# Trainium2, 8 cores: the first FFN projection of a sequence block as one level of Strassen's method, with 4 KB buffers

## The chip, the cores and the metric

The kernel runs on the 8 cores of one Trainium2 chip. Each core computes 2048 of the 16384 tokens with the whole of every weight, and the cores exchange nothing. A time is the device time of the slowest core in microseconds (us).

## What is computed

```python
# x: 16384 tokens x 2048; LN: (x - mean) / sqrt(var + 1e-5)
state = butterfly(u @ W_b_rank @ W_b_state)         # 2048 -> 64 -> 256
y = state @ W_c_rank @ W_c_model + D_vec * u        # 256 -> 64 -> 2048
x = LN(u + y)
def bit_linear(x, w, b):
    # x in whole steps of its row's largest magnitude / 127,
    # w in {-1, 0, 1} times the mean of |w| over the whole matrix
    return x_dq @ w_dq.T + b
h = silu(bit_linear(x, gate_w, gate_b)) * bit_linear(x, val_w, val_b)  # 8192
x = LN(x + bit_linear(h, out_w, out_b))             # 8192 -> 2048
```

The scale of a weight matrix is the mean magnitude of all its 16.8 million elements, so each of the three float32 matrices (67.1 MB) is read twice by every core: once for the sum, once to be rounded.

## The kernel before

**First stage** (L544 to L627 on TensorE): 16 tiles of 128 tokens. `rank`, `state` and `model` compute u plus the attention part in float32 (for u itself, matmuls with a diagonal matrix `dgm`, L591); ScalarE and VectorE normalise and round; `turn` transposes into `X` (bf16, 64 KB a partition, all 2048 tokens). At the same time `sum_gw` (L1128) sums the gate weights' magnitudes, four 1 MB tiles for each token tile.

**First projection**: 128 jobs in the list `JOBS`, each one tile of 128 FFN rows of the gate or the value matrix against all 2048 tokens: 64 matmuls of 128x512 (L672) into one of two PSUM sets of 2048 columns, `pA` and `pB`. A weight tile (8 KB a partition, ring `wst` of 4) is scaled and rounded by ScalarE (`round_w`, L1155) and clipped to {-1, 0, 1} by VectorE (`clip_w`, L849). VectorE takes a job from PSUM times `srow`; a gate gets SiLU on ScalarE (L1209), a value job is combined with its gate (L930), stored to `h_scr`, and its magnitude's maximum kept in `hmax` (ScalarE L1231, VectorE L890). The first 28 gate tiles go to memory (`sg_scr`) and come back later, since the value matrix can be rounded only after its own sum: those loads (`vst`, L1236) lie in jobs 0 to 26. From job 28 the out matrix is summed (L1160), from job 78 it is rounded (L1168), clipped (L859) and turned into the seven sums of a Strassen step by VectorE (`combine_ow`, L868), and stored (`oq_scr`).

**Second projection**: already one level of Strassen's method: 4 groups of 512 tokens, 7 products of 128 matmuls each (L708). h is loaded back (`hs`, 512 KB a load), scaled (L1006) and rounded (L1192). Then come the residual, the norm and the output.

Every load and store of the first two stages is issued by SyncE in one order written out by hand; an issue that waits holds up those behind it. Semaphores tie the engines: `v_wq` (weights clipped) and `v_ev` (PSUM set free) are what TensorE waits for.

Of the kernel before, what the change touches and what calls it, by code (L numbers as in the profile page):

```python
# [11 lines left out]
I32 = mybir.dt.int32  # L12
# [23 lines left out]
NWS = 4  # L36
NWQ = 4
# [9 lines left out]


JOBS = [(G_, i) for i in range(NA)]
for _k in range(NA):  # L50
    JOBS += [(G_, NA + _k), (V_, NA + _k), (V_, _k)]
for _i in range(2 * NA, NH):
    JOBS += [(G_, _i), (V_, _i)]
VORDER = [i for m, i in JOBS if m == V_]
VAL_AT = [[] for _ in range(NJ)]
for _q in range(NH):
    VAL_AT[_q * (NVA - 1) // NH].append(_q)
OWS = NA
OWQ = OWS + 50
OW_AT = [[] for _ in range(NJ + 1)]  # L60
for _q in range(NH):
    OW_AT[OWS + _q * 49 // NH].append(_q)
    OW_AT[OWQ + _q * (NJ - 5 - OWQ) // NH].append(NH + _q)
# [4 lines left out]
B11, B21, T2, T1, T3, B22, T4, B12 = range(8)  # L68
# [3 lines left out]
PRODUCTS = ["A11", "A12", "S2", "S1", "S3", "S4", "A22"]  # L72
NPR = len(PRODUCTS)
# [59 lines left out]

def build_program(debug=False):
# [6 lines left out]
    ut_h = dram_in("ut", [NU, 2, 128, 8 * UT])  # L141
# [17 lines left out]
    sg_scr = nc.dram_tensor("sg_scr", [NA, 128, TOK], F32, kind=scr_kind).ap()  # L159
    h_scr = nc.dram_tensor("h_scr", [NH, 128, TOK], F32, kind=scr_kind).ap()  # L160
# [12 lines left out]
    acc_w = [keep("acc_g", [128, NH]), keep("acc_v", [128, NH])]  # L173
    acc_o = keep("acc_o", [128, NH])
# [5 lines left out]
    junk = keep("junk", [128, 2048], BF16)  # L180
    wst = [keep("wst%d" % i, [128, DM]) for i in range(NWS)]
    os_ = [keep("os%d" % i, [128, DM]) for i in range(2)]
    park = keep("park", [128, TOK])
    habs = keep("habs", [128, TOK])

# [3 lines left out]

    def shared(name, shape, dt=F32):  # L190
        return p12.enter_context(nc.sbuf_tensor(name, shape, dt))

    X = shared("X", [128, NK, TOK], BF16)
    srow = shared("srow", [128, TOK])

    ph1 = contextlib.ExitStack()

    def first(name, shape, dt=F32):
        return ph1.enter_context(nc.sbuf_tensor(name, shape, dt))

# [1156 lines left out]
```

## Time and profile before

| | |
|---|---|
| timed runs | 3081.22 and 3160.54 us, median 3120.88 us |
| the profiled execution | 3079.39 us |
| its span on the slowest core (7) | 3077.9 us; other cores 3049.3 to 3072.0 us |
| first stage, by the first matmul of L672 | 0 to 372.9 us |
| first projection, to the last matmul of L672 | 372.9 to 2173.7 us |
| second projection and output | 2173.7 to 3077.9 us |
| TensorE busy | 94% of the span |
| VectorE, ScalarE, GpSimd busy | 47%, 41%, 2% |
| moved by DMA | 809.9 MB, mean 263 GB/s |

The profile is one execution seen by the hardware profiler on its slowest core; its time is the span and 1.5 us around it. Engine names in it: PE is TensorE, PEld its weight loads, DVE VectorE, ACT ScalarE, POOL GpSimd, SP SyncE.

### The profile page before, as it was taken

Reading aid. Unit: us, or ns where it says so; the run is one execution under the profiler, and the core shown is the slowest. Engines: PE = TensorE matmul, PEld = TensorE weight load, DVE = VectorE, ACT = ScalarE, POOL = GpSimd, SP = SyncE. Lnnn points to the kernel's source line nnn. Section 1 sums busy time; section 2 is a strip of 40 time slices with the busy share of each in tenths; the row PEclk is TensorE's granted clock in tenths of the full one; section 3 lists DMA queues with packets and bytes.
Section 4 is the critical chain, followed back from the end, with each engine's and each line's share of the span. In section 5 each row is a group of like instructions: output and inputs, shape, how many; then the busy total and the mean of one; then the engine's idle time right before and its main releaser. Section 6 shows DMA issues by size and latency. Waiting matters only on the chain.

```text
span 3077.9 us, 33275 instructions; the slowest of 8 cores (3049.3 to 3077.9 us)
## 1 busy us (share of the span) xinstructions
PE 2886.6 (94%) x13004; PEld 1344.9 (44%) x13004; DVE 1441.9 (47%) x1178; ACT 1264.1 (41%) x1126; POOL 72.5 (2%) x20
## 2 busy tenths in 40 slices
PE   7899699998999999999999999999779889989998
PEld 4555344443444444444444444444334334434443
DVE  3444422222354444545588778886544635335101
ACT  3666465666444445444344444454323322122101
POOL 0222100000000000000000000000000000000000
PEclk7777599999999999999999999999889989999999
DMA  7999699999677777777698888995879898687654
GB/s 254 315 318 301 214 289 316 323 335 313 224 248 247 254 255 249 262 246 246 206 322 286 292 274 289 310 297 183 249 246 264 240 297 269 216 276 237 222 188 150
DMA packets 238666, 809.88 MB, mean 263 GB/s; under 512 B 14128, under 2 KB 129136, under 8 KB 166128
## 3 DMA queue, kind: packets, MB, share of 16 engines
q1 hardware_dynamic: 203696, 740.65, 73.4%
q10 hardware_dynamic: 34816, 67.12, 7.1%
q8 instruction: 104, 1.70, 0.2%
q14 instruction: 50, 0.41, 0.1%
HBM read 648.33 MB, written 159.38 MB: 262 GB/s over the span
## 4 chain that ended last, share of the span: by engine, by line
PE 63%; DMA 22%; DVE 6%; issue 3%; DVEq 3%; ACT 2%; SPq 1%; POOL 0%; ACTq 0%; POOLq 0%
PE pA L672 18%; PE pB L672 18%; PE pB L708 10%; PE pA L708 10%; DMA park<-sg_scr 4%; DMA hb<-vw 4%; DMA os<-ow 3%; DMA os<-oq_scr 2%; PE pA L591 2%; PE pA L587 2%; DMA sg_scr<-park 2%; DMA sg_scr<-sg 2%; DMA wst<-h_scr 2%; DMA wst<-gw 2%; DVEq L872 1%
## 5 line engine op out<-in xcount | busy, mean ns | idle before, releaser
L672 PE MATMUL pA<-X,wq 128*128 128x512 bf16 x4096 | 896.1, 379 | 12.1 <-DVE sg L915 6.3
L672 PE MATMUL pB<-X,wq 128*128 128x512 bf16 x4096 | 900.0, 381 | 7.7 <-DVE sg L915 7.0
L672 PEld LDWEIGHTS pA<-X,wq 128*128 128x128 bf16 x4096 | 400.7, 98 | 497.6 <-issue 17.2
L672 PEld LDWEIGHTS pB<-X,wq 128*128 128x128 bf16 x4096 | 401.7, 98 | 494.8 <-issue 15.7
L708 PE MATMUL pB<-os,hq 128*128 128x512 fp8e4 x1216 | 280.0, 391 | 42.3 <-ACT hq L1192 21.5
L1192 ACT ACTIVATE hq<-wst 128x512 f16<-128x512 int32 x256 | 146.8, 621 | 386.8 <-DVE wst L1006 383.7
L708 PE MATMUL pA<-os,hq 128*128 128x512 fp8e4 x1184 | 272.2, 391 | 25.3 <-DMA os<-oq_scr 13.2
L1231 ACT ACTIVATE habs<-hb 128x2048 f32<-128x2048 f32 x63 | 120.2, 1908 | 398.1 <-DVE hmax L890 216.9
L1155 ACT ACTIVATE wst<-wst,cols 128x2048 int32<-128x2048 f32 x128 | 254.1, 1987 | 19.6 <-DVEq L830 17.7
L1006 DVE TENSOR_TENSOR wst<-wst,park 128x1024 int32<-128x1024 f32 x128 | 154.9, 1223 | 216.3 <-DMA wst<-h_scr 215.0
L1168 ACT ACTIVATE os<-os,cols 128x2048 int32<-128x2048 f32 x64 | 128.0, 2002 | 265.2 <-DMA os<-ow 265.2
L708 PEld LDWEIGHTS pB<-os,hq 128*128 128x128 f16 x1216 | 121.1, 100 | 197.3 <-issue 63.4
L708 PEld LDWEIGHTS pA<-os,hq 128*128 128x128 f16 x1184 | 117.6, 100 | 176.6 <-issue 46.4
L915 DVE TENSOR_TENSOR sg<-pA,srow 128x2048 f32<-128x2048 f32 x36 | 82.4, 2289 | 219.3 <-PE pA L672 111.6
L868 DVE TENSOR_TENSOR oqb<-oqb 128x1024 fp8e4<-128x1024 fp8e4 x128 | 154.0, 1224 | 7.7
L849 DVE TENSOR_SCALAR wq<-wst 128x2048 bf16<-128x2048 int32 x128 | 156.0, 1219 | 1.1 <-ACT wst L1155 1.0
L921 DVE TENSOR_TENSOR hb<-pB,srow 128x2048 f32<-128x2048 f32 x35 | 80.1, 2288 | 156.5 <-PE pB L672 156.0
L708 PE MATMUL pA<-owb,hq 128*128 128x512 fp8e4 x608 | 136.9, 384 | 9.5 <-DMA owb<-oq_scr 8.3
L1209 ACT ACTIVATE sg<-sg,gbc,cols 128x2048 f32<-128x2048 f32 x50 | 104.5, 2091 | 97.9 <-DVE sg L915 97.9
L890 DVE TENSOR_TENSOR hmax<-hmax,habs 128x2048 f32<-128x2048 f32 x63 | 143.8, 2282 | 0.0
L1128 ACT ACTIVATE wst<-wst 128x2048 f32<-128x2048 f32 x60 | 114.1, 1903 | 69.9 <-DMA wst<-gw 69.9
L708 PE MATMUL pB<-owb,hq 128*128 128x512 fp8e4 x576 | 127.6, 379 | 5.4 <-ACT hq L1192 2.9
(138 smaller groups left out, 1845.6 us busy)
## 6 DMA issues: line engine op xcount, KB each, us to landing
os<-ow SPq DMA_DIRECT2D x128, 1024.0 KB, 10.5
wst<-gw SPq DMA_DIRECT2D x124, 1024.0 KB, 12.5
os<-oq_scr SPq DMA_DIRECT2D x75, 1024.0 KB, 7.4
wst<-vw SPq DMA_DIRECT2D x64, 1024.0 KB, 9.1
h_scr<-hb SPq DMA_DIRECT2D x64, 1024.0 KB, 10.8
wst<-h_scr ACTq DMA_DIRECT2D x128, 512.0 KB, 8.1
owb<-oq_scr SPq DMA_DIRECT2D x37, 1024.0 KB, 8.0
os<-vw SPq DMA_DIRECT2D x32, 1024.0 KB, 17.3
```

What stands on the lines that cost most here:

```text
L672: mm = e.matmul(ps[:, n * 512:(n + 1) * 512], wq[j % NWQ][:, k, :], X[:, k, n * 512:(n + 1) * 512], start=(k == 0), stop=(k == NK - 1))
L708: mm = e.matmul(ps[:, at:at + 512], a[:, kt, t * 128:(t + 1) * 128], owb[w % NOW][:, k, n * 512:(n + 1) * 512], start=fresh and kt == 0, s ...
L849: e.tensor_scalar(wq[j % NWQ][:, :, :].rearrange("p k h -> p (k h)"), wst[j % NWS][:, :].bitcast(I32), 1.0, -1.0, ALU.min, ALU.max).then_i ...
L868: return e.tensor_tensor(oqb[b % 2][:, out, :], oqb[b % 2][:, x, :], oqb[b % 2][:, y, :], ALU.subtract, saturate=False)
L890: e.tensor_tensor(hmax[:, :], hmax[:, :], habs[:, :], ALU.max).then_inc(v_max, 1)
L1006: e.tensor_tensor(hs[r % NHS].bitcast(I32), hs[r % NHS], shrow[:, g * 512:(g + 1) * 512].unsqueeze(1) .to_broadcast([128, 2, 512]), ALU.mu ...
L1128: e.activation(x[:, :] if j < NH - NWS else junk[:, :], x[:, :], AF.Abs, accum_out=acc_w[0][:, j:j + 1]).then_inc(a_abs, 1)
L1155: e.activation(wst[j % NWS][:, :].bitcast(I32), wst[j % NWS][:, :], AF.Identity, scale=col(inv)).then_inc(a_wq, 1)
L1168: e.activation(os_[n % 2][:, :].bitcast(I32), os_[n % 2][:, :], AF.Identity, scale=col(C_TOI)).then_inc(a_oq, 1)
L1192: op = e.activation(hq[HOME[g]["A%d%d" % (n + 1, half)]][:, 2 * i:2 * i + 2, :], x[:, :, n * 256:(n + 1) * 256], AF.Copy)
L1209: e.activation(sg[b][:, :], sg[b][:, :], AF.Silu, bias=gbc[:, i:i + 1], scale=col(C_TG)).then_inc(a_silu, 1)
L1231: e.activation(habs[:, :], hb[v % 2][:, :], AF.Abs).then_inc(a_habs, 1)
```

## The change

A pair of FFN tiles (256 rows) is split into halves of rows and of the model dimension, `X` into halves of the model dimension and of the tokens. The Winograd form of Strassen's step then needs 7 products of 16 matmuls (8 contraction tiles, two column blocks of 512) for what took 8. There are 64 pairs in the list `PAIRS`: 16 gate pairs whose results are stored, 16 gate and 16 value pairs in turn, and 16 value pairs whose gates are loaded again. `X` becomes seven pieces in float16 (112 KB a partition), filled in the first stage by `put` (for every second token tile four subtractions more). Per pair:

- VectorE: four clips of 1024 columns, three sums of weight pieces, one addition of PSUM into a buffer, one in PSUM, four scalings; for a value pair four gated products and four maxima. GpSimd: the fourth weight sum (`sum_4`), and the scaling of one quarter (`scale_22`).
- ScalarE: four roundings, copies `fork` (PSUM to PSUM), `keep_u2` and `keep_m5` (PSUM to buffer), four SiLU or magnitudes.
- PSUM is four quarters of 1024 columns: `pR`, `pQ` and two `P` that alternate by pairs.

All loads and stores become 4 KB a partition (512 KB): one ring of 7 slots holds the weights of every purpose in one order (`STREAM`), and eight buffers of 4 KB hold results. The sums of the value matrix lie in pairs 0 to 14 (8 or 9 half tiles a pair, three of them on VectorE), those of the out matrix in pairs 15 to 28, its rounding in pairs 30 to 46 (8 half tiles beside a gate pair, 7 beside a value pair). The four differences of the out matrix's Strassen step move from VectorE to GpSimd, their destination has one buffer in place of two, and a block is stored in two parts (`store_oqa`, `store_oqb`).

In the first stage the matmuls with `dgm` become float32 transposes, and VectorE scales u beforehand (`scale_u`); `rank` works on 128 tokens at a time; 24 half tiles of the gate matrix are summed ahead of tile 0, 6 with every token tile, 8 after the last. The last pair orders its products so that the second token half ends last. The second projection keeps its products; its weights and h lie in other buffers.

```diff
-JOBS = [(G_, i) for i in range(NA)]
-for _k in range(NA):
-    JOBS += [(G_, NA + _k), (V_, NA + _k), (V_, _k)]
...
+NG1 = 16
+PAIRS = [(G_, i) for i in range(NG1)]
+for _i in range(NG1, NH // 2):
+    PAIRS += [(G_, _i), (V_, _i)]
+NV0 = len(PAIRS)
+PAIRS += [(V_, _i) for _i in range(NG1)]
...
+VS_N, OS_N = NG1 - 1, 14
+N_TV = NG1 - 1
+OS0 = NG1 - 1
+N_TO = OS0 + OS_N
+OQ0, OQ1 = N_TO + 1, NV0 - 1
...
+    X = p12.enter_context(nc.sbuf_tensor("X", [128, 7, 8, 8, 128], F16))
+    wq = p12.enter_context(nc.sbuf_tensor("wq", [128, 9 * 1024], F16))
...
+        def columns(piece, w, dst, n, fresh, between=None):
+
+            for k in range(8):
...
+                mm = e.matmul(dst[:, n * 512:(n + 1) * 512],
+                              w[:, k * 128:(k + 1) * 128],
+                              X[:, piece, 4 * n:4 * n + 4, k, :],
+                              start=fresh and k == 0, stop=(k == 7),
+                              skip_group_check=not fresh)
...
+        for n in range(LAST):
+            P = pP(n)
+            e.wait_ge(v_s2, n + 1)
+            e.wait_ge(a_fork, n + 1)
+            product(T2, ws2, P, False).then_inc(p_m6, 1)
+            e.wait_ge(v_s1, n + 1)
+            if n == 0:
                 e.wait_ge(a_z, NT)
             else:
...
+                e.wait_ge(v_q, 3 * n - 1)
+            product(T1, ws1, pQ, True).then_inc(p_m5, 1)
+            e.wait_ge(v_wc, 4 * n + 4)
+            product(B21, w12(n), pR, False).then_inc(p_m2, 1)
+            e.wait_ge(a_u2, n + 1)
+            e.wait_ge(v_s3, n + 1)
+            product(T3, w21(n), P, False).then_inc(p_m7, 1)
...
+            e.wait_ge(v_wc, 4 * n + 5)
+            product(B11, w11(n + 1), pP(n + 1), True).then_inc(p_m1, 1)
+            e.wait_ge(a_m5, n + 1)
+            e.wait_ge(g_s4, n + 1)
+            product(B22, ws4, pQ, False).then_inc(p_m3, 1)
+            e.wait_ge(v_c22, n + 1)
+            product(T4, w22(n), P, False).then_inc(p_m4, 1)
...
+            if q % 4 == 0 and b >= 2:
+                e.wait_ge(g_u3, b - 1)
+            if q % 4 in (1, 2) and b >= 1:
+                e.wait_ge(st_oqa, 16 * b)
+            if q % 4 == 2 and b >= 1:
+                e.wait_ge(g_u2, b)
+            if q % 4 == 3 and b >= 1:
+                e.wait_ge(st_oqb, 16 * b)
...
+        for n in range(NPAIR):
+            sum_4(n)
+            if n >= 1:
+                combine(X_ACT[n - 1][7])
+            for k in range(5):
+                combine(X_ACT[n][k])
+            scale_22(n)
+            for k in range(5, 7):
+                combine(X_ACT[n][k])
```

New functions that these call:

```python
def take_12(n):                      # VectorE
    ...
    e.tensor_tensor(pQ, pQ, buf(home(n, Q12)), ALU.add)
    e.drain()
    scaled(n, Q12, pQ, ALL)
    if is_value(n):
        gated(n, Q12, ALL).then_inc(v_h, 1)

def combine(items):                  # GpSimd, b = block, q = half tile
    ...
        if q % 4 == 1:
            ...
            minus(b, U1, O12, O11).then_inc(g_u1, 1)
        if q % 4 == 2:
            minus(b, U3, O22, O12).then_inc(g_u3, 1)
            ...
            minus(b, U2, O22, U1).then_inc(g_u2, 1)
        if q % 4 == 3:
            ...
            minus(b, U4, O21, U2).then_inc(g_ot, 1)
```

## Rows read from the trace of the kernel before

**Rows 1.** Profile page, parts 1 and 2: busy time by engine, the span in 40 slices.

```profile
PE 2886.6 (94%) x13004; PEld 1344.9 (44%) x13004; DVE 1441.9 (47%) x1178; ACT 1264.1 (41%) x1126; POOL 72.5 (2%) x20
...
PEclk7777599999999999999999999999889989999999
...
GB/s 254 315 318 301 214 289 316 323 335 313 224 248 247 254 255 249 262 246 246 206 322 286 292 274 289 310 297 183 249 246 264 240 297 269 216 276 237 222 188 150
```

**Rows 2.** Windows of the three stages: busy us (instructions) by engine, clock, DMA share, GB/s.

```profile
0.00:373.00 373.00, 301.34 (x1193) 183.36 (x1194) 151.96 (x236) 202.26 (x228) 72.50 (x20) 0.72 0.87 280
373.00:2174.00 1801.00, 1778.07 (x8204) 804.09 (x8202) 956.40 (x596) 871.74 (x577) 0.00 (x0) 0.99 0.82 273
2174.00:3078.00 904.00, 807.20 (x3608) 357.48 (x3608) 333.53 (x348) 190.08 (x322) 0.00 (x0) 0.95 0.76 237
```

**Rows 3.** Chain that ended last, first stage and start of the second: start, us, what.

```profile
105.36 2.00 PE pA L587 x2
107.36 2.00 PE pA L591 x8
...
123.31 7.23 PE pB L564 x32
130.54 1.05 PE pA L587 x2
131.59 1.09 PE pA L591 x8
...
372.86 15.62 PE pA L672 x64
...
402.29 13.81 PE pA L672 x64
```

**Rows 4.** Windows inside the first two stages, columns as in Rows 2.

```profile
100.00:300.00 200.00, 180.55 (x740) 110.15 (x740) 84.69 (x111) 123.03 (x141) 45.20 (x10) 0.74 0.99 319
450.00:750.00 300.00, 295.90 (x1369) 133.35 (x1368) 70.39 (x41) 184.10 (x145) 0.00 (x0) 1.00 0.99 325
800.00:1500.00 700.00, 698.96 (x3241) 317.06 (x3240) 327.44 (x172) 318.54 (x228) 0.00 (x0) 1.00 0.72 247
1550.00:2120.00 570.00, 560.78 (x2583) 253.12 (x2581) 456.33 (x305) 270.03 (x139) 0.00 (x0) 0.99 0.90 293
```

**Rows 5.** Two windows of the last stage, columns as in Rows 2.

```profile
2230.00:2240.00 10.00, 7.59 (x24) 2.53 (x24) 3.31 (x3) 3.44 (x6) 0.00 (x0) 0.68 1.03 331
2700.00:2750.00 50.00, 34.64 (x148) 14.53 (x146) 14.57 (x14) 11.47 (x20) 0.00 (x0) 0.92 0.99 319
```

**Rows 6.** Groups of instructions by line and shape: busy us, mean ns of one, idle time before.

```profile
L1155 ACT ACTIVATE wst<-wst,cols 128x2048 int32<-128x2048 f32 x128 | 254.1, 1987 | 19.6 <-DVEq L830 17.7 <-DVEq L838 1.9
L849 DVE TENSOR_SCALAR wq<-wst 128x2048 bf16<-128x2048 int32 x128 | 156.0, 1219 | 1.1 <-ACT wst L1155 1.0
...
L890 DVE TENSOR_TENSOR hmax<-hmax,habs 128x2048 f32<-128x2048 f32 x63 | 143.8, 2282 | 0.0
...
L930 DVE SCALAR_TENSOR_TENSOR hb<-hb,vbc,sg 128x2048 f32<-128x2048 f32 x35 | 82.3, 2351 | 3.6 <-issue 0.4
...
L1025 DVE TENSOR_TENSOR hq<-hq 128x2048 f16<-128x2048 f16 x64 | 78.4, 1225 | 6.6 <-issue 0.9
...
L1043 DVE SCALAR_TENSOR_TENSOR wst<-pB,cols,wst 128x1024 f32<-128x1024 f32 x16 | 20.1, 1282 | 79.5 <-PE pB L708 76.5 <-DMA wst<-x_scr 2.8 <-issue 0.2
...
L1277 POOL TENSOR_TENSOR park<-park,obb 128x2048 f32<-128x2048 f32 x8 | 36.2, 4520 | 188.9 <-DVE gbx L788 188.9
...
L956 DVE TENSOR_TENSOR hb<-pB,srow 128x512 f32<-128x512 f32 x4 | 2.7, 683 | 0.0
...
L1225 ACT ACTIVATE habs<-hb 128x512 f32<-128x512 f32 x4 | 2.5, 626 | 7.8 <-DVE hb L961 7.8
```

**Rows 7.** View of the DMA issues: bytes, KB each, median us to landing.

```profile
h_scr<-hb SPq DMA_DIRECT2D x64, 1024.0 KB, 10.8
...
oq_scr<-oqb SPq DMA_DIRECT2D x32, 896.0 KB, 6.3
```

More of the change, by code:

```diff
@@ new lines, with share, weights, spread @@
+Q11, Q22, Q12, Q21 = range(4)
+B11, B21, B22, T1, T4, T2, T3 = range(7)
+VS_N, OS_N = NG1 - 1, 14
[3 more added lines that the diff above has]
+OQ0, OQ1 = N_TO + 1, NV0 - 1
+def share(total, weights, i):
+    w = [sum(weights[:k]) for k in range(len(weights) + 1)]
+    return range(w[i] * total // w[-1], w[i + 1] * total // w[-1])
+def weights(first, last, gate, value):
+    return [gate if PAIRS[n][0] == G_ else value for n in range(first, last)]
+NGAP = 8
+def spread(items):
+    return [[x for i, x in enumerate(items) if i * NGAP // len(items) == k]
+            for k in range(NGAP)]
@@ new lines @@
+X_ACT = [spread([]) for _ in range(NPAIR)]
+X_DVE = [[] for _ in range(NPAIR)]
+for _n in range(VS_N):
+    _h = list(share(NHALF, [1] * VS_N, _n))
+    X_DVE[_n] = [("vs", _q) for _q in _h[-3:]]
+    X_ACT[_n] = spread([("vs", _q) for _q in _h[:-3]])
+for _n in range(OS0, N_TO):
+    _h = list(share(NHALF, weights(OS0, N_TO, 10, 8), _n - OS0))
+    _d = 2 if PAIRS[_n][0] == G_ and _n > OS0 else 0
+    X_DVE[_n] = [("os", _q) for _q in _h[len(_h) - _d:]]
+    X_ACT[_n] = spread([("os", _q) for _q in _h[:len(_h) - _d]])
@@ new lines @@
+for _n in range(OQ0, OQ1):
+    X_ACT[_n] = spread([("oq", _q) for _q in
+                        share(NHALF, weights(OQ0, OQ1, 8, 7), _n - OQ0)])
+W_AFTER = {0: 0, 2: 1, 3: 2, 4: 3}
+STREAM = [("gs", _j) for _j in range(NHALF)]
+FROM = []
+for _n in range(NPAIR):
+    FROM.append(len(STREAM))
+    for _k in range(NGAP):
+        STREAM += X_ACT[_n][_k]
+        if _k in W_AFTER and _n + 1 < NPAIR:
+            STREAM.append(("w", 4 * (_n + 1) + W_AFTER[_k]))
+FROM.append(len(STREAM))
+AT = {_x: _m for _m, _x in enumerate(STREAM)}
@@ new lines, in clip_ows, with total @@
+        def clip_ows(items):
+            for what, q in items:
+                if what == "oq":
+                    if q == 0:
+                        e.drain()
+                    clip_ow(q)
+        def total(base, acc, sums, count, done):
+            e.wait_ge(sums, count)
+            e.drain()
+            e.tensor_reduce(col(base), acc[:, :], AX.X, ALU.add
+                            ).then_inc(done, 1)
+        for k in range(3):
+            clip_w(0, k)
+        sum_1(0)
+        clip_w(0, 3)
@@ L1058, in mean_z, with norm @@
                                    ).then_inc(v_mean, 1)
-        def norm(g, half):
-            for t in range(2 * half, 2 * half + 2):
+        def norm(g, part):
+            for t in range(2 * part, 2 * part + 2):
                 s = 4 * g + t
@@ L1085, in dve @@
         scales(4, NT, pset[1])
-        for step in FIRST[6:10]:
+        for step in FIRST[10:14]:
             make(step)
@@ L1255, in act @@
         seen = 32
-        for r in range(1, seen):
+        for r in range(3, seen):
             round_h(r)
```

1588 lines of the change are left out of this document (982 added, 606 removed).

## Prediction

> **What bounds the kernel now.** I began with the page: TensorE is busy for 94% of the span, the other engines for less than half [rows 1]. The average hides three stages with different limits, so the windows come next [rows 2]. In the first stage TensorE's clock is granted at 0.72 and the DMA engines are busy for 0.87 of it; between 100 and 300 us their share is 0.99 at 319 GB/s [rows 4]. The chain comes to the same step of a fourth tile 79.5 us later (130.54 and 210.06 [rows 3]), so a token tile takes 19.9 us; it moves 6.3 MB (4.2 of gate weights, 1.05 of u, 1.05 stored): that is the rate of the DMA engines, 316 GB/s. In the second stage the chain is one unbroken row of 13.81 us jobs, 64 matmuls of 0.2158 us [rows 3]: 128 x 13.81 = 1768 us of the 1801 us. TensorE bounds it. The lost 33 us lie where the DMA share is near 1 or VectorE waits for a DMA: 450 to 750 us runs at 325 GB/s with TensorE losing 4 us in 300, and 1550 to 2120 us at 293 GB/s with 9 us lost; between them, at 247 GB/s, nothing is lost [rows 4]. In the last stage 3584 matmuls of the same length make 773 us of 904.
>
> **The sum, step by step** (against the profiled execution: 373 + 1801 + 904 = 3078 us of span, and 1.5 us around it).
>
> *TensorE in the second stage.* 64 pairs x 7 x 16 = 7168 matmuls in place of 8192. At 0.2158 us that is 24.2 us a pair and 1547 us: 221 us less. This is what can be won. The other engines and the DMA have 7/8 of the time for work that doesn't shrink, so each is costed per pair of 24.2 us.
>
> *DMA.* In MB per pair: weights 2.10 always; the value sums 67.1/15 = 4.47 and stored gates 2.10 in pairs 0 to 14, together 8.67; the out sums 67.1/14 = 4.79 and on average 1.05 of h in pairs 15 to 28, together 7.94; its rounding 67.1/17 = 3.95, its stored sums 29.4/17 = 1.73 and h 1.11 in pairs 30 to 46, together 8.88; 6.3 in pairs 48 to 63. At the 325 GB/s of [rows 4] these are 26.7, 24.4, 27.3 and 19.4 us. So in the first and third part the DMA engines replace TensorE as the bound. Ends: 333 GB/s, from the densest slices of the page (335) [rows 1], gives 26.0 and 26.7 us; the 293 of the old rounding part gives 29.6 and 30.3. Transfers half as long: the nearest rows are the last stage's, where h comes in 512 KB loads with rows of 2 KB and weights in rows of 1 KB, and 319 and 331 GB/s still flow [rows 5]; I take no loss, and 319 in place of 325 (2%) as the bad end.
>
> *VectorE.* A 512-column PSUM scaling takes 0.68 us, a 2048-column maximum 2.28 [rows 6]: 0.15 fixed and 1.04 ns a column, so 1.22 for 1024. A gated product is 1.28 (by its 1024-column PSUM row), a clip or a float16 sum half of 1.22 and the fixed part, 0.69. A gate pair: 7 x 0.69 + 5 x 1.22 = 10.9, with some 1 us for drains 11.9. A value pair: 4 x 1.28 + 4 x 1.22 = 10.0 more, with drains 22.1. With 8 clips of the out matrix a gate pair has 17.4, with 7 a value pair 26.9. Two in turn average 22.1, under 24.2, but a value pair alone is over it, and TensorE's waits on VectorE have slack of only one to four products (3.5 to 14 us).
>
> *ScalarE.* 1024 columns cost 1.07 (between 0.63 for 512 and 1.99 for 2048 [rows 6]), 1.25 with a read of the accumulator or as SiLU: 12.6 for a gate pair, 22 with 8 sums of the out matrix, 21 beside a value pair: up to 91% of 24.2, in one fixed order.
>
> *GpSimd.* Its only known price is 4.52 us for 2048 float32 columns [rows 6]. For 1024 in float16 or fp8 no row exists; half of it, 2.27, is the nearest, and no row excludes less (1.2, a VectorE pass) or 4.52. At 2.27: 4.5 a pair, with two blocks of four differences 22.7: nearly full.
>
> *The third part* is where these meet, in VectorE's queue. A block's second clip waits until the store of the block before has landed. From its third clip on: up to two differences on GpSimd (2.3 to 4.6), SyncE's order, a landing of 6.3 to 10.8 us by the two stores of [rows 7], so 10 to 15 us, where the queue leaves some 9. Each of two blocks a pair so stalls VectorE about 4 us: (17.4 + 26.9)/2 + 8 = 30. Behind the stalled clip stand the next pair's clips and the taking of PSUM, so TensorE waits. I take 30.0 us (DMA alone 27.3).
>
> *The parts.* Pairs 0 to 14: 15 x 27.0 = 405 (26.7 and a little; 26.0 to 27.6). Pairs 15 to 28: three engines within 10% of each other: 14 x 25.5 = 357 (24.4 to 26.5). Pairs 30 to 46: 17 x 30.0 = 510 (27.3 to 33). Pairs 29 and 47: 49. Pairs 48 to 63: VectorE at 22.1 of 24.2 with a wait on GpSimd's `scale_22` ahead of its last product: 16 x 24.9 = 398 (24.3 to 26). Together 1719, 82 less than now.
>
> *First stage.* The 24 half tiles ahead of tile 0 and two tiles of u end at about 48 us (14.7 MB); after that a token tile moves 5.2 MB, 16.4 us at 319 GB/s. On TensorE a tile takes 4 x 2.00 + 2 for the transposes at the low clock (1.2 GHz), 4 x 1.05 + 1.5 at the high one [rows 3], `rank` at least half of 7.2 and at most all, turning 2, and in series VectorE's scaling of u (2.4): 15 to 21 us. I take 18.2: 48 + 15 x 18.2 + 35 for the last tile's norm, turning, pieces and threshold (31 now) = 356, 17 less than now; 331 to 400.
>
> *Last stage.* Same products, same bytes, same prices; the handover from the first projection has its scales ready a little earlier: 903, within 15 us.
>
> Sum: 356 + 1719 + 903 + 1.5 = **2980 us**, 3.2% under 3079. The median shown, 3121 us, is that of two runs 79 us apart; my number is meant for executions like the profiled one, and 2% of it (62 us: faster is below 3018, slower above 3141) is what a measurement can tell from no change.
>
> **Rivals.** *Everything fits* (0.12): VectorE's queue never waits for a store, and the DMA engines run at 333. 391 + 342 + 459 + 49 + 389 = 1630 and 340 for the first stage give 2875 us. For it: in the old rounding part VectorE was 80% busy and TensorE 98% [rows 4]. Against it: 8.88 MB a pair was never carried at that rate.
>
> *The shared SBUF port* (0.28), the way to slower. No row of this trace shows a VectorE instruction with two SBUF inputs beside one of GpSimd; the 16 old additions ran beside copies from PSUM and all took 4.5 us. If the two engines exclude each other there, the third part adds up in place of overlapping: GpSimd 21.5 a pair, VectorE's SBUF-only work 10.3 (gate) and 19.6 (value), together 36.5 on average even with the PSUM work hidden; if every GpSimd start also holds VectorE's queue, 22.1 + 9.5 x 2.27 = 43.7. In pairs 48 to 63 it adds 1.6 each. That gives 2980 + 17 x 6.5 + 26 = 3117 up to 3239 us; from 38 us a pair in the third part the change is slower by over 2%. I put half of the 0.28 on either side of that point. The Trainium skill states just this rule (SBUF — State Buffer, section "SBUF: two separate sides"): a VectorE operation in a two-port mode, or with two SBUF inputs against a GpSimd one that reads SBUF, takes the shared pair for its whole length and the other blocks.
>
> *The gain is eaten in small waits* (0.15): in-order ScalarE and VectorE at 90% miss TensorE's short deadlines in every part (28.0, 27.0, 33, 26.0: 1824 us), and the first stage stays on the low clock at 20 us a tile (383): 3112 us at worst, 3050 in the middle, within 2%.
>
> The Trainium skill (DMA: Bandwidth & Descriptors, section "Bandwidth") says to batch DMAs to at least 1 MiB and has 2 us plus bytes at 436 GB/s for a single one. By that an estimate for single 512 KB transfers is 0.7 of the 1 MB rate, and the third part would take 39 us; the 331 GB/s of [rows 5] with 512 KB loads in flight speak against it, and I give it no share.
>
> **Chances.** Forecast 0.45 (own range 2925 to 3018), everything fits 0.12, shared port 0.28, small waits 0.15. Faster by over 2%: 0.57; within 2%: 0.14 + 0.15 = 0.29; slower: 0.14. The range 2875 to 3130 leaves out the best of the fitting cases (about 0.05) and the upper half of the port's (0.14).
>
> **What the profile after would show.** First matmul of the new projection near 356 us. 16-matmul products of 3.45 us everywhere. Pairs 0 to 14 at a DMA share of 0.99 and 26.7 to 27.5 us; pairs 30 to 46 near 30 us, VectorE's waits there put down to the store of the sums or to GpSimd; pairs 48 to 63 under 25 us. Wrong if GpSimd differences take well over 2.3 us or VectorE's sums and maxima grow beside them (port), if pairs 0 to 14 run at 24.2 (the DMA ceiling is not 325), or if the first stage stays at 373.

## The result, and where the profile after puts the time

The changed kernel takes **3286.6 us** (median of 11 runs) beside 3085.7 us for the kernel before on the same chips (10 runs): ratio **1.065, interval 1.062 to 1.069**. It is slower by 6.5%; 2980 us was forecast. Some executions of either kernel are slow ones, in which the cores of one die show a lower clock: they count in the medians, the ratios compare the others alone. The profiled execution has a span of 3284.9 us on its slowest core, 3250.6 on its fastest.

The page first, parts 1, 2 and 4, against [rows 1]: TensorE's busy time fell by 137 us, not by the 221 of the count, as its clock fell too (0.92 in the second stage for 0.99), and its share from 94 to 84%. VectorE has 492 us more, GpSimd 638 more. The chain is no longer TensorE's: VectorE with its sequencer ("DVEq") holds 29%, TensorE 28%, the DMA engines 23%.

```profile
PE 2750.1 (84%) x11996; PEld 1251.1 (38%) x11996; DVE 1934.1 (59%) x1904; ACT 1473.7 (45%) x1903; POOL 710.8 (22%) x276
...
PEclk6676699899999999888888889999989999999999
...
PE 28%; DMA 23%; DVEq 20%; ACT 10%; DVE 9%; issue 7%; SPq 2%; POOL 1%; ACTq 0%; POOLq 0%
```

Then windows, columns as in Rows 2: the stages (the first cut at 397 us, 15 before it ends), and one stretch inside each part that the forecast named (first stage, pairs 0 to 14, 15 to 28, 30 to 46).

```profile
0.00:397.00 397.00, 287.10 (x1172) 171.00 (x1172) 212.08 (x316) 206.34 (x349) 71.76 (x20) 0.67 0.86 255
397.00:2397.00 2000.00, 1661.20 (x7216) 723.36 (x7216) 1383.90 (x1239) 1075.57 (x1231) 639.04 (x257) 0.92 0.81 252
2397.00:3285.00 888.00, 801.76 (x3608) 356.73 (x3608) 338.14 (x351) 191.76 (x324) 0.00 (x0) 0.96 0.76 242
...
100.00:300.00 200.00, 173.82 (x730) 103.29 (x729) 121.62 (x167) 102.05 (x173) 45.12 (x10) 0.68 0.86 257
...
450.00:750.00 300.00, 264.30 (x1173) 115.95 (x1171) 145.69 (x154) 182.27 (x229) 49.59 (x20) 0.95 0.97 295
...
880.00:1270.00 390.00, 348.58 (x1559) 153.27 (x1558) 250.84 (x236) 271.46 (x366) 74.92 (x29) 0.97 0.89 280
...
1300.00:1900.00 600.00, 423.07 (x1695) 176.59 (x1696) 437.43 (x358) 294.52 (x282) 344.98 (x147) 0.83 0.74 224
```

The first matmul of the projection comes at 412.4 us, the last ends near 2397. The starts of `add_22` (one a pair) give each part's period:

| part | forecast | measured | difference |
|---|---|---|---|
| first stage | 356 | 412.4 | +56 |
| pairs 0 to 14 | 27.0 each | 29.54 | 15 x 2.54 = +38 |
| pairs 15 to 28 | 25.5 | 27.87 | 14 x 2.37 = +33 |
| pairs 30 to 46 | 30.0 | 38.55 | 17 x 8.55 = +145 |
| pairs 29 and 47 | 49 | 36.3 + 28.5 | +16 |
| pairs 48 to 63, fill and drain | 24.9 | 26.24 | 14 x 1.34 = +19, and about +15 in the ends |
| last stage | 903 | 888 | -15 |

Nearly half of the miss of 307 us is the third part. Its waits, 1300 to 1900 us of the changed kernel (engine, line waited for, what ended it: us, times, longest):

```profile
ACT dbuf L1676 <- DVE dbuf L1243: 159.2, 22, 12.7
PE pB L921 <- DVE dbuf L1289: 148.9, 16, 13.1
DVE wq L1205 <- ACT st L1638: 80.3, 35, 4.8
DVE st L1320 <- DMA oq_scr<-st: 68.3, 26, 5.8
```

Once a pair TensorE waits 9 us for `add_22` (L1289), which itself lasts 1.2: the wait is for VectorE's queue to come to it. VectorE is busy for 437 of the 600 us and stands in its own order for ScalarE's rounding (L1638) and for the stores of the sums. ScalarE in its turn waits for VectorE's gated products (159 us), so its rounding is late for a reason that lies partly in VectorE's own queue. TensorE's low clock (0.83 here) is not what holds the part up: no wait of VectorE for TensorE is in this list. On the chain that ended last, the landing of the stores has 25% of this stretch, more than any other line. What VectorE is busy with, same stretch (columns as in Rows 6):

```profile
L1320 DVE TENSOR_SCALAR st<-st 128x1024 fp8e4<-128x1024 int32 x101 | 117.8, 1173 | 68.4 <-DMA oq_scr<-st 68.3
L1205 DVE TENSOR_SCALAR wq<-st 128x1024 f16<-128x1024 int32 x61 | 63.8, 1046 | 82.7 <-ACT st L1638 80.3
L1243 DVE SCALAR_TENSOR_TENSOR dbuf<-dbuf,vbc 128x1024 f32<-128x1024 f32 x29 | 49.6, 1710 | 3.0 <-issue 0.4
L1299 DVE TENSOR_TENSOR hmax<-hmax,dbuf 128x1024 f32<-128x1024 f32 x29 | 39.5, 1361 | 2.7
L1252 DVE TENSOR_TENSOR dbuf<-pA,srow 128x1024 f32<-128x1024 f32 x30 | 36.6, 1219 | 1.1
```

A clip that lasts 0.69 us elsewhere has a mean of 1.17 and 1.05, a gated product 1.71 for 1.28; the operations that read PSUM (L1252) keep their 1.22. One case from the timeline (start, us): GpSimd's `scale_22` begins 0.51 us before a clip and ends at 1704.91; the clip ends 0.55 us after that.

```profile
1702.12 2.79 POOL L1842 TENSOR_TENSOR dbuf<-dbuf,srow 128x1024 f32<-128x1024 f32 x1
...
1702.63 2.83 DVE L1320 TENSOR_SCALAR st<-st 128x1024 fp8e4<-128x1024 int32 x1
```

### The profile page after: what moved, and what is told of

Its sections match the earlier page's. It is cut to its first block, busy times and chain, and to the rows that moved or that the text cites. A ratio compares the mean times of both kernels' runs of the same rounds, so it can differ in the third digit from the quotient of the medians.

```text
span 3284.9 us, 37940 instructions; the slowest of 8 cores (3250.6 to 3284.9 us)
## 1 busy us (share of the span) xinstructions
PE 2750.1 (84%) x11996; PEld 1251.1 (38%) x11996; DVE 1934.1 (59%) x1904; ACT 1473.7 (45%) x1903; POOL 710.8 (22%) x276
## 4 chain that ended last, share of the span: by engine, by line
PE 28%; DMA 23%; DVEq 20%; ACT 10%; DVE 9%; issue 7%; SPq 2%; POOL 1%; ACTq 0%; POOLq 0%
PE pB L1041 8%; PE pA L1041 8%; DVEq L1240 6%; DMA st<-vw 5%; DMA oq_scr<-st 5%; DMA st<-gw 4%; DMA st<-h_scr 4%; DVEq L1273 4%; ACT st L1638 3%; PE pA L855 3%; PE pB L921 3%; DVEq L1298 2%; DVE hmax L1299 2%; DVEq L1204 2%; DVEq L1223 2%
## 5 line engine op out<-in xcount | busy, mean ns | idle before, releaser
L921 PE MATMUL pB<-X,wq 128*128 128x512 f16 x4096 | 978.9, 400 | 257.4 <-DVE dbuf L1289 194.3
L921 PE MATMUL pA<-X,wq 128*128 128x512 f16 x3072 | 704.9, 387 | 67.9 <-DVE dbuf L1252 67.9
L921 PEld LDWEIGHTS pB<-X,wq 128*128 128x128 f16 x4096 | 413.5, 102 | 808.2 <-issue 380.9
L921 PEld LDWEIGHTS pA<-X,wq 128*128 128x128 f16 x3072 | 303.4, 99 | 452.8 <-issue 110.0
L1205 DVE TENSOR_SCALAR wq<-st 128x1024 f16<-128x1024 int32 x256 | 203.8, 796 | 446.0 <-ACT st L1638 435.8
L1638 ACT ACTIVATE st<-st,cols 128x1024 int32<-128x1024 f32 x256 | 289.2, 1137 | 46.5 <-DMA st<-gw 39.3
L1041 PE MATMUL pB<-st,hq 128*128 128x512 fp8e4 x1216 | 274.3, 386 | 24.5 <-ACT hq L1747 13.0
L1041 PE MATMUL pA<-st,hq 128*128 128x512 fp8e4 x1184 | 264.6, 384 | 11.2 <-DMA st<-oq_scr 6.2
L1846 POOL TENSOR_TENSOR st<-st 128x1024 fp8e4<-128x1024 fp8e4 x96 | 222.8, 2329 | 162.4 <-DVE st L1320 160.4
L1690 ACT ACTIVATE st<-st 128x1024 f32<-128x1024 f32 x197 | 205.9, 1045 | 84.1 <-DMA st<-vw 72.0
```

The lines of the kernel that those rows point to most:

```text
L921: mm = e.matmul(dst[:, n * 512:(n + 1) * 512], w[:, k * 128:(k + 1) * 128], X[:, piece, 4 * n:4 * n + 4, k, :], start=fresh and k == 0, st ...
L1041: mm = e.matmul(ps[:, at:at + 512], a[:, kt, t * 128:(t + 1) * 128], owb[w % NOW][:, k, i * 512:(i + 1) * 512], start=fresh and kt == 0, s ...
L1205: e.tensor_scalar(W_AT[k](n), slot(AT["w", 4 * n + k] % NS) .bitcast(I32), 1.0, -1.0, ALU.min, ALU.max).then_inc(v_wc, 1)
L1638: e.activation(x.bitcast(I32), x, AF.Identity, scale=col(inv)).then_inc(a_wq, 1)
L1690: e.activation(x, x, AF.Abs, accum_out=acc[:, q:q + 1]).then_inc(done, 1)
L1846: return e.tensor_tensor(oq_piece(b, out), oq_piece(b, x), oq_piece(b, y), ALU.subtract, saturate=False)
```

## The experiments

Times of single parts are us a pair from each run's profile; P1 to P4 stand for pairs 0 to 14, 15 to 28, 30 to 46 and 48 to 62. In the changed kernel they are 29.54, 27.87, 38.55 and 26.24.

**The prices by themselves.** A program without the block: loads and stores of 1 MB with rows of 8 KB, three to one, then of 512 KB with rows of 4 KB, then VectorE and GpSimd alone and side by side.

```
load(i, ring[2048 columns], gw tile); every fourth: store(out, stb)
load(i, ring[1024 columns], vw half tile); every fourth: store(blk, stb)
```

> No part of the block is computed here; the kernel only measures prices. First the DMA engines of all 8 cores: three 1 MB loads with rows of 8 KB to one such store; three 512 KB loads with rows of 4 KB (every second half of 8 KB rows) to one such store; 512 KB loads from contiguous blocks; 1 MB loads; 512 KB loads, no stores in the last three. Theory D (shorter rows cost rate): the second phase is 7 to 10% slower per byte than the first (325 against 300 GB/s), and the fifth than the fourth. Rival: they agree within 2%, and the lower rate in the changed kernel comes from its own order of issues. Then VectorE and GpSimd alone and side by side, 1024 columns each. Theory P (the two exclude each other): beside GpSimd's fp8 differences (2.0 us each alone) VectorE's maxima of two SBUF tensors and its int32 clips wait out whole GpSimd instructions, so that eight of 2 us and 24 of 1.22 us take some 45 us instead of 29, while scalings out of PSUM and sums along a row stay at 1.22 us. Rival: all stay at the price they have alone.

The two windows, one in each transfer part, give the same rate (323 to 334 GB/s over the cores for the long rows, 325 to 331 for the short):

```profile
100.00:200.00 100.00, 0.00 (x0) 0.00 (x0) 1.00 1.00 330
300.00:400.00 100.00, 0.00 (x0) 0.00 (x0) 1.00 1.00 331
```

The groups of the engines: L245 to L251 are GpSimd alone, L191 VectorE alone; side by side ran L209 with L254, L214 with L257, L219 with L260, L224 with L263, L229 with L266.

```profile
L209 DVE TENSOR_TENSOR ov<-xb,xa 128x1024 f32<-128x1024 f32 x24 | 41.8, 1812 | 51.7 <-POOLq L239 51.5
L224 DVE TENSOR_TENSOR ov<-xh 128x1024 f16<-128x1024 f16 x32 | 34.8, 1159 | 0.8 <-issue 0.7
L219 DVE TENSOR_SCALAR ov<-xi 128x1024 f16<-128x1024 int32 x32 | 33.0, 1104 | 0.5 <-issue 0.2
L214 DVE TENSOR_TENSOR ov<-pA,xa 128x1024 f32<-128x1024 f32 x24 | 27.4, 1217 | 0.4 <-issue 0.2
L229 DVE TENSOR_REDUCE acc<-xb 128x1 f32<-128x1024 f32 x24 | 27.3, 1211 | 0.4 <-issue 0.2
...
L245 POOL TENSOR_TENSOR og<-xa,xb 128x1024 f32<-128x1024 f32 x8 | 18.4, 2338 | 999.1 <-DVEq L181 999.1
L248 POOL TENSOR_TENSOR og<-xh 128x1024 f16<-128x1024 f16 x8 | 16.6, 2115 | 0.1
L251 POOL TENSOR_TENSOR og<-x 128x1024 fp8e4<-128x1024 fp8e4 x8 | 15.7, 2002 | 0.1
...
L191 DVE TENSOR_TENSOR ov<-xa,xb 128x1024 f32<-128x1024 f32 x8 | 9.2, 1221 | 942.3 <-DMA stb<-idf 942.3
```

Eight maxima of two SBUF operands keep VectorE busy for 9.2 us alone, so 24 should take 27.6 us; they took 41.8 beside eight fp8 operations of GpSimd: each held VectorE up for 14.2/8 = 1.8 us, nearly all of its own 2.0. Float16 differences and clips (4.9 us for eight alone) lose much the same, 1.9 and 1.7 us for each; an operand in PSUM or a single float32 operand that is only reduced does not. GpSimd loses too: its fp8 operations beside the maxima have a mean of 2.99 us. That is the exclusion that the Trainium skill states (SBUF — State Buffer, section "SBUF: two separate sides"), and the trace agrees.

**GpSimd out of the last part.** `sum_4` and `scale_22` on VectorE, which gets 1.9 us a pair more to do. Same computation.

```diff
-            sum_4(n)      # on GpSimd
-            scale_22(n)
+            sum_4(n)      # on VectorE, after take_21(n - 1)
+            scale_22(n)   # on VectorE, after sum_3(n + 1)
```

> The fourth weight sum and the scaling of the fourth quarter move from GpSimd to VectorE, 1.9 us more work a pair for VectorE; the differences stay on GpSimd. Theory P: pairs 48 to 62 fall from 26.22 to 24.2 to 25.2 us, since VectorE loses two waits of 1 to 2.3 us each; total some 20 to 50 us less. Rival V (VectorE is simply full): they rise to 28 us, total 25 us more or over.

3248.9 us, ratio 1.054 (1.050 to 1.057). P4 fell from 26.24 to **24.28**, TensorE's own 24.2. VectorE's groups from 2000 to 2350 us, the changed kernel's and then this one's:

```profile
L1299 DVE TENSOR_TENSOR hmax<-hmax,st 128x1024 f32<-128x1024 f32 x27 | 58.7, 2174 | 2.5
L1243 DVE SCALAR_TENSOR_TENSOR dbuf<-dbuf,vbc 128x1024 f32<-128x1024 f32 x27 | 56.6, 2096 | 2.8 <-issue 0.4
```

```profile
L1256 DVE SCALAR_TENSOR_TENSOR dbuf<-dbuf,vbc 128x1024 f32<-128x1024 f32 x29 | 37.2, 1284 | 2.7
...
L1312 DVE TENSOR_TENSOR hmax<-hmax,st 128x1024 f32<-128x1024 f32 x29 | 35.5, 1225 | 2.7
```

Two operations a pair lose 0.81 and 0.95 us of lengthening, 1.76 together, and the pair is 1.96 shorter. TensorE's one wait of size in the changed kernel's stretch is for VectorE, 23.4 us in 350 or 1.8 a pair. In the last part the shared port is shown to be the loss.

**The differences on VectorE**, and then all of GpSimd's work in the projection.

```diff
-                    minus(b, U1, O12, O11)  # on GpSimd, U3, U2, U4 alike
+                minus(b, U1, O12, O11)      # on VectorE, behind the clips
```

> The differences of the out matrix go back to VectorE (8 of 1.22 us more in a pair), GpSimd keeps the fourth weight sum and the one scaling. Theory P: VectorE has 17.4 + 9.8 and 26.9 + 8.5 us of its own in a gate and a value pair, so pairs 30 to 46 take 32 to 35 us in place of 38.6; total 3190 to 3230. Rival S or V (stores, or a VectorE that is simply full): 40 us or more a pair, total over 3300.

> Nothing of the pairs but the last is left on GpSimd. Theory P: pairs 48 to 62 at 24.2 to 25.2, pairs 30 to 46 at 33 to 36 us, pairs 15 to 28 at 27; total 3160 to 3210. Rival V: slower than the changed kernel everywhere.

P3 was 40.20 with the differences alone and 38.98 with everything on VectorE, where theory P had 32 to 35 and 33 to 36: it missed twice. The second has a ratio of 1.058 (1.049 to 1.068); of the first, the two lowest executions took 3296.8 and 3301.5 us beside 3068 to 3072 of the kernel before. Taking GpSimd's work away by giving it to VectorE gains nothing there: VectorE's busy time in 1300 to 1900 us rose from 437 to 473 us, as its waits for rounding and stores fell. That fits a part bound by VectorE's queue, however the time in it comes about. P4 was 24.28 in the second, as above.

**Short stores.** The two stores of a block carry 1024 of 4096 and 1024 of 3072 bytes a partition (the last stage then reads other pieces).

```diff
-            e.dma_start(oq_scr[b, :, 0:4, :]..., oqb[:, 0:4096])
+            e.dma_start(oq_scr[b, :, 0:4, :]...[:, 0:1024], oqb[:, 0:1024])
```

> Of each block of the out matrix only one piece in either part is stored (128 KB in place of 512 and 384 KB) and the second projection reads those two pieces for all seven (so its values are others). GpSimd works in full. Theory P: pairs 30 to 46 gain at most the 4.2 us a pair that VectorE waited for the stores, 34 us or more; total 3215 to 3280. Rival S: they fall to 30 us, total about 3140.

P3 37.31, 1.2 less. I read it first as "the stores are not the cause". The DMA issues say otherwise: a store of 128 KB landed 5.2 us after its issue, one of 512 KB 6.5. A smaller transfer had not taken the wait away: 40 of the 68 us in 600 were left.

**Small differences.** GpSimd's four differences of a block do 32 of 1024 columns from the second block on; in a second run the stores are short too, and `sum_4` and `scale_22` are on VectorE. (A first version cut them in every block and gave no result, as the rest of the pieces then held no numbers; 27 to 30 us a pair had been expected of it if the port was the cause.)

```diff
+            c = slice(0, 1024 if b < 1 else 32)
-            return e.tensor_tensor(oq_piece(b, out), oq_piece(b, x), ...)
+            return e.tensor_tensor(oq_piece(b, out)[:, c], ...)
```

> Left out: GpSimd's four fp8 differences of each output-weight block do 32 of 1024 columns for every block but the first (9.3 us of GpSimd's work in a pair become some 1 us; the fp8 pieces stored are partly stale). Nothing else changes; the bytes stored and loaded stay. The store test gave 37.3 us a pair in the third part against 38.6, the test with the differences moved to VectorE 40.2, the one without any GpSimd work 39.0. Theory P (GpSimd's operations hold VectorE's two-SBUF-operand ones up, and the sum of that is most of the excess over the 30 us I forecast): without the differences the third part falls to 30 to 33 us a pair, VectorE's fp8 clips fall from 1.16 us mean to under 0.8. Rival Q (VectorE's in-order queue is long by its own waits for the rounding of ScalarE and the stores; GpSimd adds only its few us of blocking): 35 to 37 us, about the 2 to 3 us of blocking less, and TensorE still waits for the additions and takes of VectorE. I hold Q somewhat likelier than P now, 0.55 to 0.45. Other parts unchanged (29.5, 27.9, 26.2).

> Left out: as in the run before, the differences do 32 columns after the first block, and the two stores of a block carry 1024 of 4096 and 1024 of 3072 bytes a partition; and the sum S4 and the scaling of X22's activation are on VectorE. So GpSimd does next to nothing in the third part, the stores are short, and VectorE has 1.9 us more of work. Theory P: 28 to 30 us a pair in the third part (no blocking, no stores, VectorE's work 22.8 us). Rival Q: 31 to 34 us, as the waits between VectorE and ScalarE on weight pieces stay; VectorE's queue then still has waits of 4 us or more a pair for ScalarE's rounding. Last part 24.3 us a pair under both.

P3 was **35.15** and 33.14. Without the differences VectorE's busy time falls, and its wait for the stores grows, from 68 to 111 us in 600 (windows and waits, 1300 to 1900 us):

```profile
1300.00:1900.00 600.00, 451.36 (x1862) 190.05 (x1860) 370.26 (x392) 325.01 (x310) 147.62 (x161) 0.88 0.81 244
```

```profile
DVE st L1320 <- DMA oq_scr<-st: 110.8, 33, 7.0
DVE wq L1205 <- ACT st L1638: 99.3, 39, 4.8
```

Theory P missed both (30 to 33 and 28 to 30); rival Q, the queue's own waits, had 35 to 37 and 31 to 34 and held in both. Two causes lie in series in one queue, and removing one lets part of it flow back as waits on the other.

**The wait for the stores taken away.** The stores carry 1024 bytes of a constant and are issued a block ahead, so the clips never wait for their landing; they wait for the differences instead. The pieces aren't stored. First alone, with the differences in full; then with the small differences and the two steps on VectorE.

```diff
-            e.wait_ge(g_u3, b + 1)
-            e.dma_start(oq_scr[b, :, 0:4, :]..., oqb[:, 0:4096])
+            if b >= 1:
+                e.wait_ge(g_u3, b)
+            e.dma_start(oq_scr[b, :, 0:4, :]..., ones...)
...
-                    store_oqa(q // 4 - 1)
+                    store_oqa(q // 4)
```

> Left out: the two stores of each output-weight block carry 1024 bytes a partition of a constant and not the pieces, and they are issued one block ahead, so that VectorE's clips never wait for their landing; the clips wait for GpSimd's differences alone. The differences themselves, and all else, are done in full. The short stores of before took as long to land (5.2 us) as the full ones (6.5 us), so that run had not taken the wait away. Theory R (the wait for the stores stands on the path: the addition that frees TensorE's accumulator is queued behind the clip that waits): the third part falls from 38.6 to 33 to 35 us a pair, VectorE's waits for the stores from 68 us in 600 to under 5. Rival Q' (another wait of the same queue takes its place, for GpSimd's differences or ScalarE's rounding): 36.5 to 38 us, and the waits of VectorE's clips move to GpSimd. I hold the two even. Other parts unchanged.

> Left out: as in the run before (constant stores issued a block ahead), and the differences do 32 columns after the first block; the sum S4 and the scaling of X22's activation are on VectorE. So the third part has neither waits for stores nor blocking by GpSimd; it keeps all of VectorE's and ScalarE's own work (VectorE nominally 22.8 us a pair). The run with both but with short stores gave 33.1 us a pair. If the blocking and the stores are the whole excess over what I forecast (theory R with P): 27 to 30 us a pair. Rival Q' (the ping-pong of VectorE and ScalarE over the rounded pieces bounds it in their place): 31 to 33 us, with 5 us or more a pair of waits of VectorE for ScalarE's rounding. I expect theory R with P, 0.6.

P3 was **34.97** alone and **29.35** with both: inside the ranges of theory R (33 to 35) and of R with P (27 to 30), though the waits for the rounding that the rival named stayed. Window and wait of the first, then of the second:

```profile
1300.00:1900.00 600.00, 455.37 (x1886) 192.01 (x1887) 489.39 (x397) 325.49 (x311) 376.81 (x161) 0.89 0.72 210
```

```profile
DVE wq L1210 <- ACT st L1645: 95.8, 43, 4.8
```

```profile
1300.00:1900.00 600.00, 527.55 (x2333) 229.73 (x2334) 459.78 (x514) 367.72 (x353) 52.97 (x125) 0.96 0.82 248
```

```profile
DVE wq L1210 <- ACT st L1660: 114.8, 44, 4.8
```

With these runs VectorE's time in the third part can be booked as one queue. Each share of 600 us, times the period, in us a pair (busy time and waits of one engine nearly fill any period; what shows the queue to be the bound is TensorE's wait for it, and that the period follows when a term is taken out):

| third part | VectorE busy | waits, rounding | waits, stores | sum | period |
|---|---|---|---|---|---|
| changed kernel | 28.1 | 5.2 | 4.4 | 37.7 | 38.55 |
| short stores | 28.7 | 5.0 | 2.5 | 36.2 | 37.31 |
| no wait for stores | 28.5 | 5.6 | 0 | 34.1 | 34.97 |
| small differences | 21.7 | 5.8 | 6.5 | 34.0 | 35.15 |
| neither, two steps on VectorE | 22.5 | 5.6 | 0 | 28.1 | 29.35 |

GpSimd's differences cost 6.4 us a pair of VectorE's busy time (28.1 - 21.7), all of GpSimd's work 7.9 (28.5 less 22.5 - 1.9), the stores 4.4 to 6.5, the rounding 5 to 6 in these five (3.1 in the run without GpSimd's work). Alone, differences and stores give back 3.4 and 3.6; with the two steps, together 9.2. How much of the 9.2 is the two steps' wasn't run: moved alone they left P3 at 38.60. Even this last kernel took 3104.1 us beside 3100.2 of the kernel before, one execution each on the same chip, with parts of the work left out. Of the kernels that keep the computation the best has the 1.054 above.

**First stage.** `scale_u` cut to 32 columns of one quarter (u stays unscaled), so the loop over token tiles loses VectorE's step; and, apart from that, 12 half tiles of gate weights ahead of tile 0 in place of 24. The last kernel joins the second edit with the two steps on VectorE; these two keep the computation.

```diff
-            for c in range(4):
-                op = e.tensor_tensor(u[:, c, :, :], u[:, c, :, :], ...)
+            op = e.tensor_tensor(u[:, 0, 0:1, 0:32], u[:, 0, 0:1, 0:32], ...)
```

```diff
-GS0, GS1 = 24, 3
+GS0, GS1 = 12, 3
```

> The scaling of u by 1 + D in the first stage is left out but for 32 columns. Theory L (the first stage is a serial loop of TensorE at its low clock and VectorE's scaling, 20.4 us a token tile): each tile is 2 us shorter, the first product of the projection comes at 380 to 385 us in place of 412. Rival D1 (the DMA engines bound the stage): it stays within 5 us of 412.

> One constant: the loads of gate weights for the scale that are taken ahead of the first activation tile are 12 instead of 24 of the 128 half tiles. Theory L (the serial path of the first stage starts when the queue of loads lets the first activations in, 74 us, and costs 20.4 us a tile after that): tile 0's model starts some 13 to 20 us earlier, the first matmul of the projection comes at 392 to 402 us instead of 412, and the whole is 10 to 20 us shorter. Rival M (the gate scale's loads, pushed later, take the DMA time back, as the first stage has its DMA engines 0.8 to 0.9 busy): the first matmul stays at 405 to 415 us and the time within 6 us of the changed kernel's. Later parts unchanged under both.

> The sum S4 and the scaling of X22's activation on VectorE, and 12 half tiles of gate weights ahead of the first tile instead of 24: the two edits that cost nothing of the computation. The first alone gave 1.0536 times the time of the kernel before, and 24.3 instead of 26.2 us a pair in the last part. If theory L holds the two add up: 1.0536 less 10 to 20 us, a ratio of 1.047 to 1.051. Under rival M 1.052 to 1.056. Neither brings the kernel to that of before.

Without the scaling the first matmul came at **378.7** in place of 412.4 us. The early start moved it not at all (412.2; ratio to before 1.063, 1.059 to 1.068), and the combined kernel has 1.057 (1.053 to 1.061), no better than the two steps alone. My expectation missed; rival M held. The chain of the early start shows why: the last tile's model is done at 356 us, and the stage then ends on loads of gate weights and their sums.

```profile
354.08 2.00 PE pA L855 x2
356.08 1.06 PE pA L859 x4
...
373.36 19.36 DMA st<-gw
392.80 1.16 ACT st L1598 x2
394.02 11.39 DMA st<-gw
405.61 1.16 ACT wq L1598 x2
```

**Pairs 0 to 14.** Half of each value load left out (the value scale is then that of half the weights); the row length alone, in the kernel before (tiles arrive in another order); one slot of the ring less, which keeps the computation.

```diff
+            if what == "vs":
+                dst, src = dst[:, 0:512], src[:, 0:512]
```

```diff
-            e.dma_start(wst[j % NWS][:, :], w_src(j)
+            e.dma_start(in2(wst[j % NWS][:, :]), rows4(w_src(j))
```

```diff
-            e.dma_start(slot(m % NS), src).then_inc(d_st[m % NS], 16)
+            e.dma_start(slot(m % NR), src).then_inc(d_st[m % NR], 16)
```

> Of the value matrix's half tiles only the first 512 columns are loaded for the sum (so the sum misses half), 6.4 MB a pair in place of 8.7; ScalarE makes two passes of 512 columns in place of one of 1024, 0.2 us more each. Theory D (pairs 0 to 14 are bound by the DMA engines): they fall from 29.5 to 25.5 us or less, total 60 us less. Rival A (ScalarE's fixed order): they stay at 29 us or rise.

> The kernel before, with every load and store of weights, gate tiles and hidden tiles in the first two stages still one transfer of 1 MB, but made of rows of 4 KB on the side of the memory and not of 8 KB. Changed: the halves of a tile come in another order, so the products use permuted weights; bytes, semaphores and work are the same. In the kernel before, the stretch 450 to 750 us moves 325 to 332 GB/s on the eight cores with the DMA engines 0.99 busy; in the changed kernel 295 to 305 at 0.95 to 0.97. Theory X (the row length costs in the mix of this kernel, though it didn't in the run where nothing was computed: 331 GB/s with either length): 295 to 310 GB/s in that stretch, the transfer-bound part longer and the whole kernel 15 to 40 us slower. Rival Y (row length is nothing; the changed kernel's smaller transfers, or fewer of them under way, leave its DMA engines with gaps): 322 to 332 GB/s and a time within 10 us of the kernel before. I expect Y, 0.7.

> One constant: the ring of slots into which all pieces of 512 KB are loaded has six slots and not seven, so one load fewer is under way; nothing else is touched. Row length alone took the kernel before from 328 to 322 GB/s in the stretch 450 to 750 us, and the changed kernel has 299 there. Theory Z (what is missing is the bytes under way: seven slots of 512 KB and two side slots, against four tiles of 1 MB for the weights and four for the sums in the kernel before): one slot fewer takes another 5% or more, 270 to 286 GB/s, DMA share under 0.94, pairs 0 to 14 at 31 us or more. Rival W (the depth is enough; the loss comes from the mix or from the engines' work): 292 to 302 GB/s and 29.5 to 30.3 us. I hold Z at 0.6. Pairs 15 to 29, as near the DMA limit, go the same way; the last part stays at 26.2.

With half the value loads P1 fell from 29.54 to **24.77**, with TensorE busy for all of 450 to 750 us, though ScalarE had more to do (227 us in 300 for 182): the transfers bound it. Rows of 4 KB in the kernel before gave 318 to 327 GB/s in that stretch (mean 321.8 of the eight cores, 328.4 with 8 KB on another chip), and a whole time of 1.002 (1.000 to 1.004) of it, as expected. The changed kernel has 295 to 305 (mean 299.4); the six other runs whose pairs 0 to 14 are the same have means of 303 to 306 and P1 of 29.2 to 29.9. One slot fewer gave 304 to 315 (mean 309.6) and P1 29.00: not less, as I expected; the little more is hardly beyond that spread. The same stretch of the two kernels:

```profile
450.00:750.00 300.00, 292.94 (x1348) 131.72 (x1347) 68.50 (x40) 180.55 (x141) 0.00 (x0) 0.99 0.99 319
```

```profile
450.00:750.00 300.00, 269.86 (x1190) 118.38 (x1188) 147.92 (x159) 184.41 (x230) 50.50 (x21) 0.95 0.97 304
```

## Why the prediction was wrong

It forecast 2980 us and faster; the kernel is slower, outside the range.

*TensorE, 24.2 us a pair:* right. Where its cover was restored the pair took 24.28 and 24.77 us. The 221 us were there to be won; nothing else was ready at that pace.

*The third part, 30.0:* **this step failed.** It priced VectorE's queue as nominal work with drains, 22.1, plus two stalls of 4 us at stores. The work was 20.6 busy, near the sum; the stores held it up for 4.4 and not 8. Two terms were missing: GpSimd's blocking, some 8 us of longer clips, sums and products, which I had put into a rival; and the waits of VectorE for ScalarE's rounding, 5.2, which no sum had (the rival of small waits named such waits, without this price). 20.6 + 7.9 + 5.2 + 4.4 is 38.1 of the 38.55; the terms lean on each other, so taking one out gave back less than its size (3.4 us for the 6.4 of the differences). That the run without store waits and without GpSimd takes 29.35 does not make 30.0 right: it has the 5.6 of rounding and 1.9 more of work in the place of my 8 of stores.

*The shared-port rival* had the mechanism, and its size in pairs 48 to 63: 1.6 us forecast, 1.96 measured. In the third part it had 36.5 to 43.7 and 38.55 was measured, but that is in part luck: it put 14 to 22 us of blocking on the 22.1 of work, and the blocking was 7.9; the waits for rounding and stores filled the rest. 38.55 lies past the 38 from which it had the change slower: alone it would have made 2980 + 145 + 26 = 3151 us. The slower half of it had a chance of 0.14, and the mechanism was only part of the 38.55. The other parts' misses, which no rival joined to the port, made it 3287.

*Pairs 0 to 14, 27.0:* bound by DMA as said, but at 299 GB/s and not 325. 8.67 MB at 299 are 29.0 us of the 29.54. The bad end in the text was 319. The rule of the Trainium skill to batch DMAs to 1 MiB (DMA: Bandwidth & Descriptors, section "Bandwidth") does not make the difference: 512 KB with 4 KB rows reached 331 GB/s alone. Rows of 4 KB had 2% less rate in the kernel before, on another chip, and no cost in its time. What takes the other 22 GB/s is **open**: hardly GpSimd, for with its two steps on VectorE the means of five runs were 297 to 310; not the number of slots, for one fewer was no worse.

*Pairs 15 to 28, 25.5:* 27.87, and not by the transfers: the DMA engines are 0.89 busy. From pair 18 on the starts of `add_22` lie in turn some 24 and 32 us apart, and so they do in the run with half the value loads and the one without `scale_u`; with the two steps on VectorE it is 25.3 and 30.3. Such a beat is that of the engines' order, a gate pair and a value pair in turn. The waits of 880 to 1270 us:

```profile
DVE wq L1205 <- ACT st L1638: 123.6, 36, 7.0
PE pB L921 <- DVE dbuf L1289: 20.7, 7, 3.6
PE pB L921 <- ACT dbuf L1657: 9.2, 6, 1.8
```

VectorE stands for ScalarE's rounding, and TensorE for both. The sum took the longest of three engines where two of them wait for each other; what each wait is worth here no run shows. Pair 29, where the order of work changes, costs 36.0 to 36.8 in every run and wasn't studied.

*First stage, 356:* a miss of 56 us, and of the sign. The model's first matmul of tiles 1 and 15 starts at 77.01 and 365.65 us: a tile took 20.6 us and not 18.2, most of it at the lower of TensorE's two clocks (mean 0.67, against 0.72 in [rows 2]), and the DMA engines no longer bounded it (0.86 at 257 GB/s between 100 and 300 us, against 0.99 at 319 [rows 4]), as VectorE's scaling of u stands in series between `rank` and the next model and TensorE idles there. Tile 0's model was done at 46 us, as good as the 48 forecast, but that of tile 1 began only at 77: ScalarE first takes the 24 sums of gate weights, in its order, before it empties tile 0's PSUM (71.6 us), and the chain runs through four loads of those weights. From tile 0's end to the last tile's, 378 us, it is 15 x 22.1 and not 15 x 18.2: 59 us, 22 of them this hole. The 35 us behind were 34.5.

```profile
12.41 17.54 DMA st<-gw
...
31.25 16.77 DMA st<-gw
...
49.32 10.40 DMA st<-gw
...
61.02 12.01 DMA st<-gw
...
77.01 2.04 PE pA L855 x2
```

Yet closing the hole was worth nothing by itself, as the early start showed (tile 1 at 54 us, the stage's end the same): the sums of the gate weights end as late. The serial step was worth 34.

*Last stage, 903:* 888, within the 15 us given.

The slips agree in kind: each part's forecast took the best rate or the shortest chain that a row allowed, and let the engines meet without cost.

## What to carry to other kernels

An in-order engine beside a TensorE that was covered exactly is to be priced as a queue: its work with every other engine running beside it, plus each of its waits, summed in its own order; here 73% busy was already full, a quarter being waits. A store that a queue waits for costs its landing time, and that was 5.2 us for 128 KB and 6.5 for 512: the earlier issue removed the wait, fewer bytes did not (another buffer wasn't tried). When an experiment that removes one suspect moves little, remove two before acquitting it: here either cause alone gave back 3.5 us a pair, and both together, with two steps moved as well, 9.2.

## What the runs showed that I had not expected

GpSimd takes 2.00 us for 1024 fp8 columns, 2.12 for float16 and 2.34 for float32: the narrow types are hardly cheaper, where VectorE's fall from 1.22 to 0.69 for float16. A 128 KB store lands after 5.2 us where one of 512 KB takes 6.5. And a kernel with its DMA engines 0.97 busy moved 299 GB/s where another at 0.99 moved 322 with rows of 4 KB as well; the share alone doesn't tell the rate.
